# Split output projection and gate pieces, with new instruction orders, in a cross-attention and routed-FFN kernel

**Profiler page.** One profiled execution on the slowest core, in us unless ns is written; L12 is line 12 of the kernel. 1 busy time (PEld: TensorE's weight loads), 2 busy tenths in 40 slices (PEclk: granted clock), 3 DMA queues, 4 the chain that ended last, 5 costly groups with the idle time before them and its releaser, 6 DMA issues.

```text
span 998.7 us, 24173 instructions
## 1 busy us (share of the span) xinstructions
PE 977.5 (98%) x8634; PEld 872.1 (87%) x8634; DVE 688.4 (69%) x2823; ACT 633.2 (63%) x2178; POOL 418.7 (42%) x766
## 2 busy tenths in 40 slices
PE   7889999999999999999999999999999999999998
PEld 6678889988988998898899889888988988898887
DVE  5668677676867767686776767677676767767552
ACT  4575756667575666757566675756667575666642
POOL 3134525444452544445254444525444452544330
PEclk9899999999999999999999999999999999999999
DMA  8220100101001010100101010010101001000000
GB/s 227 78 82 2 33 1 1 43 2 43 1 2 44 2 44 2 44 1 2 44 2 44 1 44 1 2 44 2 44 1 44 2 2 44 1 23 2 12 12 11
DMA packets 34886, 25.80 MB, mean 26 GB/s; under 512 B 14588, under 2 KB 34512, under 8 KB 34768
## 3 DMA queue, kind: packets, MB, share of 16 engines
q1 hardware_dynamic: 34768, 24.26, 8.1%
HBM read 20.06 MB, written 4.19 MB: 24 GB/s over the span
## 4 chain that ended last, share of the span: by engine, by line
PE 85%; DVE 10%; ACT 3%; POOL 1%; issue 1%; DMA 0%; ACTq 0%; DVEq 0%; POOLq 0%
PE bkQK L497 16%; PE bkW L497 16%; PE bkS L497 9%; PE bkS L585 7%; PE bkA L497 5%; PE bkO L622 5%; PE bkO L599 3%; PE bkS L732 3%; PE bkO L609 3%; PE bkO L600 3%; PE bkQK L508 2%; DVE pm L1397 2%; DVE perm L1464 2%; PE bkO L624 2%; PE bkS L723 2%; PE bkA L742 2%
## 5 line engine op out<-in xcount | busy, mean ns | idle before, releaser
L412 POOL TENSOR_SCALAR pm<-pm,ri 128x256 f32<-128x256 f32 (+1 forms) x512 | 214.2, 438 | 246.0 <-DVE ri L1402 244.2
L1075 ACT ACTIVATE pm<-pm,mn 128x256 f32<-128x256 f32 (+1 forms) x512 | 225.9, 444 | 65.2 <-DVE mn L1397 65.1
L1397 DVE CUSTOM_DVE_ANT_0 pm<-bkS,mask 128x256 f32<-128x256 f32 (+1 forms) x512 | 150.1, 351 | 5.6 <-PE bkS L585 5.6
L1051 ACT ACTIVATE p0F<-bkO 128x512 f32<-128x512 f32 x128 | 76.0, 594 | 92.1 <-PE bkO L600 92.1
L497 PE MATMUL bkQK<-zX,wqX 128*128 128x256 f32 x768 | 120.6, 293 | 2.0 <-DVE qkF L1386 1.4
L497 PE MATMUL bkQK<-cX,wkX 128*128 128x256 f32 x768 | 112.8, 283 | 0.3 <-DVE cX L1364 0.3
L585 PE MATMUL bkS<-qkF 64*128 64x256 f32 (+1 forms) x1024 | 106.2, 341 | 0.2 <-DVE mf L1495 0.2
L406 POOL TENSOR_TENSOR stage<-stage,rif 128x512 f32<-128x512 f32 x64 | 66.1, 1042 | 96.1 <-DVE rif L1501 95.9
L497 PEld LDWEIGHTS bkQK<-zX,wqX 128*128 128x128 f32 x768 | 100.4, 189 | 6.4 <-DVE qkF L1386 2.0
L497 PE MATMUL bkW<-wvX,cX 128*128 128x512 f32 x384 | 104.2, 406 | 1.1 <-ACT vF L1051 1.1
L585 PEld LDWEIGHTS bkS<-qkF 64*128 64x128 f32 x1024 | 85.1, 187 | 19.8 <-issue 13.7
(11 more groups left out here) (183 smaller groups left out, 1960.7 us busy)
## 6 DMA issues: line engine op xcount, KB each, us to landing
xin<-in_x SPq DMA_DIRECT2D x16, 256.0 KB, 3.0
cin<-in_ctx SPq DMA_DIRECT2D x16, 256.0 KB, 3.2
x<-in_x SPq DMA_DIRECT2D x16, 256.0 KB, 3.7
out<-stage SPq DMA_DIRECT2D x16, 256.0 KB, 2.2
stage<-in_L_ffn_W SPq DMA_DIRECT2D x2, 640.0 KB
raw<-in_L_xattn_Wv SPq DMA_DIRECT2D x4, 256.0 KB, 4.1
raw<-in_L_xattn_Wo SPq DMA_DIRECT2D x4, 256.0 KB, 4.1
stage<-in_L_ffn_W_qkv SPq DMA_DIRECT2D x1, 768.0 KB, 6.6
```

The source lines that it names most:

```text
L412: eng.tensor_scalar(blk[:, o:o + w], blk[:, o:o + w], ri[:, p % 2, j:j + 1], 1.0, ALU.mult, ALU.mult).then_inc(nm, 1)
L1051: eng.activation(dst, src, ACT.Copy).then_inc(done, 1)
L1075: eng.activation(blk[:, o:o + w], blk[:, o:o + w], ACT.Exp, bias=mn[:, p % 2, j:j + 1], scale=-1.0, accum_out=sm[:, p % 2, j:j + 1]).then_ ...
L1397: eng.tensor_tensor_reduce(blk[:, o:o + w], src, mask[:, 2 * P - w:2 * P], 1.0, 3e38, ALU.add, ALU.min, mn[:, p % 2, j:j + 1]).then_inc(sm ...
```

**Timings so far.**

| | before |
|---|---|
| median of three runs | 1001.59 us |
| profiled execution, its own time | 1000.47 us |
| its span in the profile | 998.7 us |
| TensorE busy | 977.5 us (98%) |
| VectorE busy | 688.4 us (69%) |
| ScalarE busy | 633.2 us (63%) |
| GpSimd busy | 418.7 us (42%) |
| TensorE share of the chain that ended last | 85% |
| VectorE share of that chain | 10% |

**Task.**

```python
# x, ctx: (16, 256, 256); everything in float32
def xattn(keys, queries, values, Wq, Wk, Wv, Wo):       # 16 heads of 64
    q, k, v = queries @ Wq, keys @ Wk, values @ Wv       # per head
    scores = where(tril, q @ k.T / 8, -1e30)
    return concat_heads(softmax(scores) @ v) @ Wo

def ffn(x, w_router, W_qkv, W_out, g1, g2, W1, W2, W3): # per batch entry
    idx = top_k(x @ w_router, 128)                       # 128 of 256 rows
    x_sel = x[idx]
    q, k, v = split(rmsnorm(x_sel, g1) @ W_qkv.T)        # 16 heads of 16
    x_attn = causal_attention(q, k, v) @ W_out.T
    h2 = rmsnorm(x_sel + x_attn, g2)
    x_ff = silu(h2 @ W1.T) * (h2 @ W2.T) @ W3.T          # 682 wide
    return x with rows idx set to x_sel + x_attn + x_ff

x = x + tanh(g_xattn) * xattn(ctx, layernorm(x), ctx, Wq, Wk, Wv, Wo)
x = x + tanh(g_ffn) * ffn(layernorm(x), ...)
```

**Change tried.** The output projection of a half becomes two parts, each waiting for its own quarter of the heads. The gated layer of the last entry is computed in three pieces, with banks of their own for the third piece and for the second transposition, and its W3 product starts on the first four blocks. The one-hot rows come from a form with a second operand. The Wo weights are loaded behind W_qkv and W_out. All five instruction lists have new orders, and the numbers of `warm` transposes change; shown here are parts of TensorE's list.

```diff
...
 FCH = [(0, 342), (342, DFF - 342)]
+FCH_LAST = [(0, 256), (256, 256), (512, DFF - 512)]
...
+        def pieces(b):
+            return FCH_LAST if b == B - 1 else FCH
+
+        def gate_bank(j):
+            return bkS[:, 2 * j, :] if j < 2 else bkW[:, 0:256]
+
+        def value_bank(j):
+            return bkS[:, 2 * j + 1, :] if j < 2 else bkW[:, 256:512]
+
+        def g_bank(b, k):
+            return bkO if b == B - 1 and k == 1 else bkA
...
-            for n in range(5, NRAW):
+            for n in range(5, NRAW - 2):
                 load_raw(n)
             eng.dma_start(qkv_raw, W_qkv.rearrange("(j p) d -> p j d", p=P)).then_inc(w_in4, 16)
             eng.dma_start(out_raw, W_out.rearrange("(j p) d -> p j d", p=P)).then_inc(w_in4, 16)
+            for n in range(NRAW - 2, NRAW):
+                load_raw(n)
...
-            def wo(b, half):
-
-                if b == 0:
-                    eng.wait_ge(wl, 9 + half)
-                eng.wait_ge(o_lo, b * NQ + 2 * half + 2)
-                if half == 0:
-                    eng.wait_ge(v_cp, b * 4 + 4)
-                elif b < B - 1:
-                    eng.wait_ge(v_cp, b * 4 + 6)
-                else:
-                    eng.wait_ge(f_x1, b * 2 + 1)
+            def wo(b, half, part):
+
+                if part == 0:
+                    if b == 0:
+                        eng.wait_ge(wl, 9 + half)
+                    if half == 0:
+                        eng.wait_ge(v_cp, b * 4 + 4)
+                    elif b < B - 1:
+                        eng.wait_ge(v_cp, b * 4 + 6)
+                    else:
+                        eng.wait_ge(f_x1, b * 2 + 1)
+                eng.wait_ge(o_lo, b * NQ + 2 * half + part + 1)
                 for t in range(NT):
                     mm = product(bkW[:, t * D:(t + 1) * D],
                                  [(lambda a, c=c: oX[:, a, c, t * P:(t + 1) * P], lambda a, c=c: woX[:, a, half * 4 + c, :])
-                                  for c in range(HP // 2)])
-                mm.then_inc(wp, 1)
+                                  for c in (2 * part, 2 * part + 1)], part == 0 and t == 0, part == 1 and t == NT - 1)
+                if part == 1:
+                    mm.then_inc(wp, 1)
...
             def F12(b, j):
 
-                o, w = FCH[j]
+                o, w = pieces(b)[j]
                 eng.wait_ge(fh2_lo, b + 1)
                 scored(eng, b + 2, j)
-                product(bkS[:, 2 * j, 0:w], [(lambda a, c=c: h2X[:, a, c, :], lambda a, c=c: w1X[:, a, c, o:o + w]) for c in range(NC)])
-                product(bkS[:, 2 * j + 1, 0:w], [(lambda a, c=c: h2X[:, a, c, :], lambda a, c=c: w2X[:, a, c, o:o + w])
-                                                 for c in range(NC)]).then_inc(f12, 1)
+                product(gate_bank(j)[:, 0:w], [(lambda a, c=c: h2X[:, a, c, :], lambda a, c=c: w1X[:, a, c, o:o + w]) for c in range(NC)])
+                product(value_bank(j)[:, 0:w], [(lambda a, c=c: h2X[:, a, c, :], lambda a, c=c: w2X[:, a, c, o:o + w])
+                                                for c in range(NC)]).then_inc(f12, 1)
 
             def F13(b, k):
 
-                if k == 0:
+                if b == B - 1:
+                    eng.wait_ge(fgl, b * 2 + 2 + k)
+                elif k == 0:
                     eng.wait_ge(fgl, b * 2 + 2)
                 else:
                     eng.wait_ge(fg_lo, b * 2 + 1)
                 for c in ((0, 1, 2, 3), (4, 5))[k]:
-                    mm = eng.transpose(bkA[:, (c % 4) * P:(c % 4 + 1) * P], gb[:, c * P:(c + 1) * P], ident[:, :])
+                    mm = eng.transpose(g_bank(b, k)[:, (c % 4) * P:(c % 4 + 1) * P], gb[:, c * P:(c + 1) * P], ident[:, :])
                 mm.then_inc(f13, 1)
 
-            def F14(b):
-
-                eng.wait_ge(fg_lo, b * 2 + 2)
-                product(bkA[:, 0:D], [(lambda a, c=c: gX[:, a, c, :], lambda a, c=c: w3X[:, a, c, :]) for c in range(NF)])\
-                    .then_inc(fw3, 1)
+            def F14(b, k):
+
+                if b == B - 1:
+                    eng.wait_ge(fg_lo, b * 2 + k + 1)
+                elif k == 0:
+                    eng.wait_ge(fg_lo, b * 2 + 2)
+                mm = product(bkA[:, 0:D], [(lambda a, c=c: gX[:, a, c, :], lambda a, c=c: w3X[:, a, c, :])
+                                           for c in ((0, 1, 2, 3), (4, 5))[k]], k == 0, k == 1)
+                if k == 1:
+                    mm.then_inc(fw3, 1)
...
             pv(0, 0)
             pv(0, 1)
+            weight_unit(0)
             v_proj(0, 1, 0)
-            proj(0, 5)
-            weight_unit(0)
             weight_unit(1)
             p_T0(0, 2)
+            proj(0, 5)
             weight_unit(2)
             p_T0(0, 3)
             weight_unit(3)
             p_T1(0, 1)
             weight_unit(4)
...
             for i in range(1, B - 1):
                 scores(i, 0)
                 scores(i, 1)
-                if i > 1:
-                    F8(i - 2)
                 pv(i - 1, 6)
                 pv(i - 1, 7)
                 if i > 1:
+                    F8(i - 2)
+                proj(i, 2)
+                if i > 1:
                     F10(i - 2)
-                proj(i, 2)
-                wo(i - 1, 1)
+                wo(i - 1, 1, 0)
+                wo(i - 1, 1, 1)
+                if i > 1:
+                    F11(i - 2)
                 p_T0(i, 0)
-                if i > 1:
-                    F11(i - 2)
                 proj(i, 3)
-                p_T0(i, 1)
                 if i > 1:
                     F12(i - 2, 0)
                     F12(i - 2, 1)
+                p_T0(i, 1)
...
-                    F14(i - 2)
+                    F14(i - 2, 0)
                 F2(i - 1)
                 p_T0(i, 2)
+                if i > 1:
+                    F14(i - 2, 1)
+                proj(i, 5)
                 F3(i - 1)
-                proj(i, 5)
+                wo(i, 0, 0)
                 p_T0(i, 3)
                 F4(i - 1)
...
+            wo(B - 1, 1, 0)
             F11(B - 2)
-            warm(10, 128, 'wo 15 1')
-            wo(B - 1, 1)
+            wo(B - 1, 1, 1)
             F12(B - 2, 0)
             F12(B - 2, 1)
-            warm(18, 128, 'F13 14 0')
+            warm(13, 128, 'F1 15')
+            F1(B - 1)
+            warm(6, 128, 'F13 14 0')
             F13(B - 2, 0)
-            warm(7, 128, 'F1 15')
-            F1(B - 1)
-            warm(2, 128, 'F13 14 1')
+            warm(17, 128, 'F2 15')
+            F2(B - 1)
             F13(B - 2, 1)
-            warm(18, 128, 'F2 15')
-            F2(B - 1)
-            warm(2, 128, 'F3 15')
+            warm(7, 128, 'F3 15')
             F3(B - 1)
-            F14(B - 2)
+            F14(B - 2, 0)
             F4(B - 1)
+            F14(B - 2, 1)
+            F5(B - 1)
+            warm(9, 128, 'F6 15')
+            F6(B - 1)
             F15(B - 2)
-            warm(2, 128, 'F5 15')
-            F5(B - 1)
-            warm(6, 128, 'F6 15')
-            F6(B - 1)
-            warm(35, 128, 'F7 15 0')
+            warm(26, 128, 'F7 15 0')
             F7(B - 1, 0)
-            warm(5, 128, 'F7 15 1')
+            warm(8, 128, 'F7 15 1')
...
             warm(9, 128, 'F12 15 0')
             F12(B - 1, 0)
             F12(B - 1, 1)
-            warm(18, 128, 'F13 15 0')
+            F12(B - 1, 2)
+            warm(3, 128, 'F13 15 0')
             F13(B - 1, 0)
-            warm(13, 128, 'F13 15 1')
+            warm(3, 128, 'F13 15 1')
             F13(B - 1, 1)
-            warm(9, 128, 'F14 15')
-            F14(B - 1)
+            warm(5, 128, 'F14 15 0')
+            F14(B - 1, 0)
+            F14(B - 1, 1)
             warm(14, 128, 'F15 15')
             F15(B - 1)
...
             def A12(b, j):
                 eng.wait_ge(f12, b * 2 + j + 1)
                 eng.wait_ge(fr4, b + 1)
-                w = FCH[j][1]
-                eng.activation(eb[j][:, 0:w], bkS[:, 2 * j, 0:w], ACT.Tanh, scale=rr[:, 1:2]).then_inc(fe, 1)
+                if j == 2:
+                    eng.wait_ge(fgl, b * 2 + 1)
+                w = pieces(b)[j][1]
+                eng.activation(eb[j % 2][:, 0:w], gate_bank(j)[:, 0:w], ACT.Tanh, scale=rr[:, 1:2]).then_inc(fe, 1)
 
             def A13(b, k):
                 eng.wait_ge(f13, b * 2 + k + 1)
                 n = (4, 2)[k]
-                high(gX[:, 0, 4 * k:4 * k + n, :], bkA[:, 0:n * P].rearrange("p (c n) -> p c n", c=n), fg_hi)
+                high(gX[:, 0, 4 * k:4 * k + n, :], g_bank(b, k)[:, 0:n * P].rearrange("p (c n) -> p c n", c=n), fg_hi)
...
                 for t in range(NT):
-                    eng.tensor_scalar(perm[:, t, :], iota[:, :], rank[:, t:t + 1], None, ALU.is_equal).then_inc(fpm, 1)
+                    eng.scalar_tensor_tensor(out=perm[:, t, :], in0=iota[:, :], scalar=rank[:, t:t + 1], in1=mask[:, 0:P],
+                                             op0=ALU.is_equal, op1=ALU.max).then_inc(fpm, 1)
...
             def V12(b, j):
 
```

(236 more changed lines are left out.)

103 lines of the change are left out of this document (50 added, 53 removed).

**Predicted.** The prediction took the middle as bound by TensorE and the last stage by a chain through three engines. It summed 3.5 + 1 + 1.5 = 6 us, so 1001.6 - 6 = 995.6 us, range 990.5 to 999.5.

**After the run.** Run time went down by 1.2%.

The changed kernel takes 987.94 us in the median of four runs, the kernel before 1001.16 us beside it: a ratio of 0.9876, with a 95% interval of 0.9865 to 0.9888. The change saves 13.2 us. The forecast was 995.6 us with a range down to 990.5 us, so the kernel is faster than its whole range. The profiled execution took 987.83 us, with a span of 986.1 us in place of 998.7 us.

The account below looks back on a forecast made before the run.

Parts of the forecast that it names:

- First stage, forecast 1.5 us: In the first stage, TensorE idle 4.12 us of 30 at mean clock 0.89; projections between weight units save 1.5 us.
- Middle passes, forecast 0 within 1 us: Over fourteen middle passes, only short waits hidden inside matmul times can be won: 0, with 1 us either way.
- Last stage ahead of the gate, forecast 1 us together with the one-hot rows: Earlier part of the last stage, with a 3.97 us filler, loses other work from its front; with one-hot rows 1 us.
- The last gate, forecast 3.5 us: In the last stage, shorter gating, a second transposition not waiting for copies, and W3 overlap save about 3.5 us of 7.6.
- The wait for the last piece behind the value products: In the last gate, only 170 columns instead of 340 left to gate there: 1.2 us in place of 1.97 us.
- the overlap that it counted at 1.5 us: In the last gate, two thirds of the W3 product run while the last two blocks are copied: 1.5 us.
- The way to the other side: New orders put 0.6 us waits into each of fourteen middle passes, 8.4 us, ending at 1004 us; slower given 0.07.

**Why the prediction was wrong.**

**The main cause.** The change saves 13.2 us, and more than half of it comes from the first stage. With that stage's new lists alone the kernel took 993.36 us in place of 1000.43 us, and the loop began at 68.81 us in place of 76.15 us. Ahead of the loop of middle passes, in the first stage, 22 weight units run one behind another, each a transposition on TensorE, a scaling on ScalarE and a remainder on VectorE before the next may start. From the first of them to the loop 40.3 to 40.7 us passed in six kernels at full clock, whether TensorE had 33.7 or 36.2 us of work between; only with the first output projection in one block, in its new place, were it 41.4 us. What the change does is to begin this stretch at 28.17 us in place of 34.45 us. It does so in two ways. Ahead of the first unit, the score products, the mask and exponential steps of the first heads were put ahead of other projections and of steps that split weights; with that alone the loop began at 72.30 us, from 74.81 us at full clock. Behind it, a value product and a query and key projection were put behind the first unit, with new orders of the later work and a later load of the Wo weights; with that alone the loop began at 72.33 us. With both it began at 68.81 us, and TensorE's idle time up to the loop fell from 14.4 to 9.6 us, half of it ahead of the first unit and half behind. Which single step of either part matters was not tested, nor why the stretch keeps its length.

**First stage, forecast 1.5 us: wrong, and the step that failed.** The forecast took TensorE's idle time of 4.12 us in the window from 30 to 60 us and its mean clock of 0.89, saw the weight units' chain, and counted a part of that idle time as gain. The measured term is 7.6 us in the traces, 6.0 to 6.3 us of it with the clock kept in both. The mechanism that it named, projections put between weight units, is real and was sized too low: with the part from the first weight unit on alone the loop began 2.5 us sooner. The step that failed is to take this one window for the whole of the stage's gain. Ahead of it, up to 30 us, the trace of before has another 8.2 us of idle time, which the forecast put at nothing; the new order ahead of the first unit alone was worth 2.5 us, both parts together 1.0 us more, and the clock 1.3 us. That the gaps between units could take work for nothing shows in the kernel before with fourteen useless transposes in gaps of 1.36 and 0.48 us: at full clock its loop was 40.33 us behind the first unit, against 40.32 us without them. Useless work there brought no gain but by the clock; useful work did, since it had stood ahead of the first unit. The trace bears out the advice of the Trainium skill's page "Perfetto Trace Analysis", section Optimization Strategy, to find what an engine waits for and then to "determine how to make those dependencies start sooner, or complete faster": here sooner, by 6.28 us, not faster.

**The clock.** The forecast named 0.89 and gave it no price of its own. In the profiled execution of the kernel before it was at 0.5 for 6.83 us (1.2 in place of 2.4 GHz), with TensorE busy nearly throughout; half of that is 3.4 us. The loop came only 1.3 us later than in an execution of the same first stage at full clock. From the first weight unit to the loop TensorE was busy for 36.6 us in place of 33.7 us, and idle for 5.1 us in place of 6.6 us: half of the added busy time fell into time in which it would have waited. The Trainium skill's page "TensorE: Matmul & The Clock Gate", section Terms, puts the penalty at about the throttled time times one half; by it 3.4 us would be lost, an estimate. The two traces here show 1.3 us. Other executions lost more: with the new order ahead of the first weight unit alone, two executions at a mean clock of 0.995 took 3.0 us longer than the eight others, and the slowest of the kernel before, at 0.994, 2.6 us longer than those at 1.000. In the changed kernel all four executions had a mean clock of 1.0. The kernel before had one from 0.994 to 1.000 in 23 executions, with 1002.0 to 999.4 us, so the change also takes away some of this spread.

**Middle passes, forecast 0 within 1 us: right in its bound.** Over fourteen passes 0.96 us were saved (815 us to 814 us), with TensorE idle for 0.08 us of 120 us in place of 0.14 us. TensorE's idle time over all fourteen fell from 2.22 to 1.31 us, which is nearly all of it, where the forecast had looked for waits hidden inside matmul times. Nothing was run to tell which of the new orders brings it.

**Last stage ahead of the gate, forecast 1 us together with the one-hot rows: about right in size, wrong in one reason.** 1.5 us were saved between the picking of the rows of entry 14 and the first gate product of entry 15. The new form of the one-hot rows is not faster: its median is 350 ns against 290 ns. Up to the rows of entry 15 the stretch is 1.75 us shorter, of which TensorE's idle time gives 1.00 us (1.46 to 0.46 us). No run isolates these orders.

```profile
L1464 DVE TENSOR_SCALAR perm<-iota,rank x32: 274/290/1314, 92.6 to 957.1; 128x128 fp32r<-128x128 f32 x32
```

```profile
L1503 DVE SCALAR_TENSOR_TENSOR perm<-iota,rank,mask x32: 344/350/1358, 85.0 to 946.7; 128x128 fp32r<-128x128 f32 x32
```

These are the instructions on the one-hot rows, before and after, as minimum, median and maximum in ns.

**The last gate, forecast 3.5 us: too large by 1 us, and one of its steps did not come.** The gate in three pieces alone took 996.85 us in an execution at full clock, against 999.4 us: 2.5 us. The wait for the last piece behind the value products was 1.28 us, as forecast (1.2 us). From the end of the value products to the start of the W3 product 2.29 us passed in place of 5.28 us, 3.0 us less, where the forecast took out about 2 us. But the overlap that it counted at 1.5 us, most of the W3 product beside the copies of the last two blocks, came to 0.29 us: the copies of the first four blocks ended at 977.99 us and those of the last two at 978.34 us, so nearly all of the product stands behind both. It took 2.41 us. The products of the gate also became longer, 4.4 us for 36 narrow matmuls in place of 4.0 us for 24 wide ones, which the forecast left out. So 4.7 us remain behind the value products where the forecast had 4.1 us.

**The way to the other side**, waits of 0.6 us in each of the fourteen middle passes, did not occur: they took 1.0 us less together.

By terms the forecast counted 1.5 + 0 + 1 + 3.5 = 6 us, and the two traces show 7.6 + 1.0 + 1.5 + 2.5 = 12.6 us. At full clock the sums agree: 6.0 us of the first stage, 1.0 in the middle, 1.5 and 2.5 at the end make 11.0 us, against 999.4 - 987.9 = 11.5 us; the fallen clock makes up most of the rest of the 13.2 us.

**What to carry to other kernels.**

Where a setup stage hands work from engine to engine in a serial chain, count the idle time of the whole stage, from its start and not in one window, and ask which work ahead of the chain's first link could stand between later links, so that the chain begins sooner. Price a fall of the clock by the mark it delays, since a matmul at half speed can lie in time that would have been waiting. When an operation is cut into pieces, count the extra instructions, and see in which order the other engines take their copies, for the pieces to overlap.

**What the runs showed of the hardware.**

The granted clock of one and the same kernel differs between executions: fourteen more transposes in gaps of 1.36 and 0.48 us left seven of ten executions at a mean of 1.000. Without them it was ten of 40 executions with the same first stage (five of 23 and one of nine of the kernel before, four of eight with the new gate). So filling the gaps seems to make the fall rarer, but did not rule it out.

The gate products show what narrow pieces cost. From the start of one group of six matmuls to the next 0.94 us passed with 342 columns, 0.71 us with 256 and 0.63 us with 170, so half the columns saved a third of the time. Before, then after:

```profile
982.51 1.10 PE L497 MATMUL bkS<-w2X,h2X 128*128 128x342 f32 x6
983.45 1.11 PE L497 MATMUL bkS<-w1X,h2X 128*128 128x340 f32 x6
```

```profile
972.14 0.87 PE L514 MATMUL bkS<-w2X,h2X 128*128 128x256 f32 x6
972.85 0.88 PE L514 MATMUL bkS<-w1X,h2X 128*128 128x256 f32 x6
...
974.28 0.80 PE L514 MATMUL bkW<-w1X,h2X 128*128 128x170 f32 x6
974.91 0.83 PE L514 MATMUL bkW<-w2X,h2X 128*128 128x170 f32 x6
```
